# Steps without tiles in an order of their own; the running maximum and the row scatters moved up in tile steps

## The edit

The loop of steps now begins at step 2. What steps -2 to 1 did is written out ahead of it on each engine, as an opening for group 0 and `window(0)` and `window(1)`, in an order of its own. There the turns, the decay turn, the maximum's turn and the router's turn go into the PSUM banks that tiles use later. Loads get a new order; weight halves 12 to 15 are split in slots 0 to 3 of step 2. In tile steps the scan (`cummax`) goes from slot 3 to slot 2, `head_var` before the second half of the list steps, and the scatters ahead of the add of their slot and of the reciprocal roots in slot 3.

```diff
-SPLIT = {(-2, 7): (0,), (-1, 1): (1,), (-1, 2): (2,), (-1, 4): (3,), (-1, 6): (4,),
-         (0, 0): (5,), (0, 2): (6,), (0, 4): (7,), (0, 5): (8,), (0, 6): (9,), (0, 7): (10,),
-         (1, 0): (11,), (1, 2): (12,), (1, 4): (13,), (1, 6): (14,), (1, 7): (15,)}
+STEADY = 2
...
+        def turn_bank(g, h):
+            return HB[h] if g < STEADY + 2 else QB[h]
+
+        def decay_bank(g):
+            return YB if g < STEADY + 1 else A0
+
+        def max_bank(g):
+            return YB[:, 2 * P:3 * P] if g < STEADY + 1 else A1[:, 0:P]
+
+        def router_bank(g, h):
+            return [XB, YB][h] if g < STEADY else TB[h]
...
-            for t in range(-2, NG + 1):
+            for t in range(STEADY, NG + 1):
...
             load_c(0)
-            for half in range(3):
+            load_x_again(0)
+            for half in range(4):
                 load_w(half)
+            load_x(1)
+            load_k(1)
+            for half in range(4, 9):
+                load_w(half)
+            load_c(1)
+            load_x(2)
+            load_k(2)
+            for half in range(9, 13):
+                load_w(half)
...
+            store_x1(0)
+            for half in range(13, 2 * NE):
+                load_w(half)
+            load_x(3)
+            load_x_again(1)
+            load_c(2)
+            load_k(3)
+            store_x1(1)
+            load_c(3)
...
+            def middle(g):
+                cumsum(g)
+                decay_turn(g)
+                max_turn(g)
+
+            def window(w):
+                logd(w, (0, 1, 2))
+                if w > 0:
+                    ranks(w - 1)
+                scores(w, 0)
+                logd(w, (3,))
+                scores(w, 1)
+                if w == 0:
+                    turn(1, 0)
+                    turn(1, 1)
+                for b in range(G):
+                    values(w, b)
+                gates(w + 1)
+                middle(w + 1)
+                turn(w + 2, 0)
+                turn(w + 2, 1)
+                if w == 1:
+                    gates(3)
+                router_turn(w, 0)
+                router_turn(w, 1)
+                logits(w)
+
+            turn(0, 0)
+            turn(0, 1)
+            gates(0)
+            middle(0)
+            pe.wait_ge(s_cbf, 16)
+            window(0)
+            window(1)
...
             def tile_turn(i):
+                if i == 0:
+                    pe.wait_ge(s_rTc, 2 * STEADY)
...
-                    for half in SPLIT.get((t, j), ()):
-                        weights_high(half)
+                    if t == STEADY and j < 4:
+                        weights_high(12 + j)
...
+            def middle(g):
+                cummax(g)
+                rows_right(g)
+                max_token(g)
+
+            def window(w):
+                first = 2 + 5 * w
+                if w == 0:
+                    x_stats(1)
+                    x_moments(1)
+                else:
+                    slots_of(w - 1)
+                    for n in range(1, 5):
+                        meta(w - 1, n)
+                scores(w, 0, 0)
+                scores(w, 0, 1)
+                if w == 0:
+                    x_shift(1)
+                scores(w, 1, 0)
+                scores(w, 1, 1)
+                weights_low(first)
+                x_stats(w + 2)
+                x_moments(w + 2)
+                weights_low(first + 1)
+                for n in range(6):
+                    head_var(w, n)
+                weights_low(first + 2)
+                head_norm(w)
+                head_gamma(w)
+                x_shift(w + 2)
+                residual(w)
+                x1_stats(w)
+                x1_moments(w)
+                gates_biased(w + 1)
+                x1_shift(w)
+                log_forget(w + 1)
+                decay_in(w + 1)
+                middle(w + 1)
+                if w == 1:
+                    gates_biased(3)
+                weights_low(first + 3)
+                for n in range(14):
+                    router(w, n)
+                meta(w, 0)
+                weights_low(first + 4)
+
+            weights_low(0)
+            gates_biased(0)
+            log_forget(0)
+            decay_in(0)
+            middle(0)
+            weights_low(1)
+            window(0)
+            window(1)
...
-                    if j == 3 and m is not None:
-                        cummax(m)
...
+                    if j == 1 and w is not None:
+                        for n in range(6):
+                            head_var(w, n)
                     if j == 1 and listed:
                         for n in range(8, 16):
                             list_step(r, n)
-                    if j == 1 and w is not None:
-                        for n in range(6):
-                            head_var(w, n)
-                    if j == 2 and f is not None and t > -2:
+                    if j == 2 and m is not None:
+                        cummax(m)
+                    if j == 2 and f is not None:
                         x_moments(f)
...
             def step(t, w, m, f, r):
                 for j in slots(t):
                     i = tile_of(t, j)
+                    if j in (0, 1, 3) and r is not None:
+                        scatter(r, j)
...
+                    if j == 2 and r is not None:
+                        scatter(r, j)
                     if live(i - 2):
...
                         add(i - 2)
-                    if j < G and r is not None:
-                        scatter(r, j)
```

More of the change, by code:

```diff
@@ L409, in _ @@
             load_c(0)
-            for half in range(3):
+            load_x_again(0)
+            for half in range(4):
                 load_w(half)
-            def step(t, w, m, f, r):
[L414 to L433, removed]
+            load_x(1)
[7 more added lines that the diff above has]
+                load_w(half)
+            sp.dma_start(rows[SPARE:SPARE + P, :], pad_rows).then_inc(s_spare, 16)
+            sp.dma_start(out[NT:NT + P, :], pad_rows[:, 0:D]).then_inc(s_spare, 16)
+            store_x1(0)
[7 more added lines that the diff above has]
+            load_c(3)
+            def step(t, w, m, f, r):
+                if f is not None:
                     load_x(f)
@@ L442, in step @@
                         load_rows(i + 2)
-                    if j == 0 and t > 0 and f is not None:
+                    if j == 0 and f is not None:
                         load_k(f)
-                    if j == 1 and t > 1 and w is not None:
+                    if j == 1 and w is not None:
                         load_x_again(w)
-                    if j == 3 and t >= 0 and f is not None:
+                    if j == 3 and f is not None:
                         load_c(m + 1)
@@ L464, in turn @@
                     pe.wait_ge(s_xn, g + 1)
-                if h == 0:
+                if g < STEADY + 2:
+                    after(pe, s_qk, 2 * (g - 1) + h + 1)
+                elif h == 0:
                     after(pe, s_u, 4 * (g - 1))
@@ L476, in turn @@
                     for j in range(CK):
-                        mm = pe.transpose(QB[h][:, (2 * b2 + j) * P:(2 * b2 + j + 1) * P],
+                        mm = pe.transpose(turn_bank(g, h)[:, (2 * b2 + j) * P:(2 * b2 + j + 1) * P],
                                           xin[:, 2 * h + b2, j * P:(j + 1) * P], ident)
@@ L482, in gates @@
                 pe.wait_ge(s_k[g % 2], 16 * (g // 2 + 1))
-                after(pe, s_lgc, g - 1)
+                after(pe, s_lgc, min(g - 1, 1) if g < STEADY + 2 else g - 1)
                 after(pe, s_csb, g)
@@ L503, in decay_turn @@
                 pe.wait_ge(s_ax, g + 1)
[L504 to L507, removed]
+                if g < STEADY + 1:
+                    after(pe, s_mm, g)
+                    after(pe, s_rTc, 2 * (g - 1))
+                else:
+                    after(pe, s_u, 4 * (g - 1) + 2)
+                    after(pe, s_sq, 4 * (g - 1) + 2)
+                    after(pe, s_qk, 2 * (g + 1))
+                pe.transpose(decay_bank(g)[:, 0:P], at[:, :, :].rearrange("p b j -> p (b j)"), ident).then_inc(s_lt, 1)
             def max_turn(g):
                 pe.wait_ge(s_scan, g + 1)
-                after(pe, s_u, 4 * (g - 1) + 3)
-                after(pe, s_sq, 4 * (g - 1) + 3)
-                pe.transpose(A1[:, 0:P], ms[:, :], ident).then_inc(s_mt, 1)
+                if g < STEADY + 1:
+                    pe.wait_ge(s_lA, g + 1)
+                else:
+                    after(pe, s_u, 4 * (g - 1) + 3)
+                    after(pe, s_sq, 4 * (g - 1) + 3)
+                pe.transpose(max_bank(g), ms[:, :], ident).then_inc(s_mt, 1)
             mask = cbf[:, B_MASK:B_MASK + P].unsqueeze(1).to_broadcast([P, NH, P])
@@ L521, in logd @@
                     pe.wait_ge(s_mm, g + 1)
-                    after(pe, s_rTc, 2 * g)
-                    pe.wait_ge(s_qk, 2 * min(g + 2, NG))
+                    if g < STEADY:
+                        after(pe, s_u, 4 * g)
```

(96 more changed lines are left out.)

## The computation

```python
x = x + xattn(layernorm(x), ctx, ctx)
x = x + ffn(layernorm(x))

# xattn, per head (4 heads of 64)
cs = cumsum(log_sigmoid(fg)); log_D = tril(cs - cs.T) + ig
D = exp(log_D - max(log_D))
C = (q @ k.T / sqrt(64)) * D
h = C / (max(abs(sum(C)), exp(-max(log_D))) + 1e-6) @ v
out = layernorm_per_head(h) * outnorm_scale

# ffn
probs = softmax(x @ router_w.T); w, e = top_k(probs, 2); w = w / sum(w)
out = sum over the two experts of w * (gelu(x @ w1[e]) @ w2[e])
```

## Baseline

| | before |
|---|---|
| time, median of 3 runs | 792.86 us (792.09 to 793.83) |
| the profiled execution's own time | 791.85 us |
| its span | 790.1 us |
| mean granted TensorE clock | 0.961 |
| PE busy | 630.3 us (80%) |
| DVE busy | 376.4 us (48%) |
| ACT busy | 344.6 us (44%) |
| POOL busy | 264.3 us (33%) |
| DMA | 68.14 MB, mean 86 GB/s |

### Its profile

The page is one execution under the profiler, slowest core; times in us unless marked ns, Lnnn a source line. Parts: engine busy times, 40 slices in busy tenths (PEclk is TensorE's granted clock), DMA queues, the critical chain, the costliest instruction groups (busy, mean ns, idle before and its releaser), DMA issues.

```text
span 790.1 us, 19005 instructions
## 1 busy us (share of the span) xinstructions
PE 630.3 (80%) x5885; PEld 492.7 (62%) x5885; DVE 376.4 (48%) x1132; ACT 344.6 (44%) x686; POOL 264.3 (33%) x198
## 2 busy tenths in 40 slices
PE   4392791591798699968997899699978999999994
PEld 3261660561766576747775667477657778777783
DVE  1538437336338343743474336544835544444441
ACT  3423532431454444535452544345443455554442
POOL 0204118117016422552255224522543523232232
PEclk9999999999999889998999899989989999999998
DMA  9796112111323242314232321232242532323221
GB/s 307 266 365 243 56 40 80 41 67 62 95 73 78 51 99 52 92 42 108 52 99 42 81 62 37 53 71 68 42 95 49 113 72 44 53 45 50 49 36 21
DMA packets 44233, 68.14 MB, mean 86 GB/s; under 512 B 4832, under 2 KB 35808, under 8 KB 44000
## 3 DMA queue, kind: packets, MB, share of 16 engines
q1 hardware_dynamic: 30848, 49.09, 19.8%
q0 software_dynamic: 13296, 17.83, 13.4%
HBM read 44.89 MB, written 23.35 MB: 86 GB/s over the span
## 4 chain that ended last, share of the span: by engine, by line
PE 56%; issue 15%; POOL 12%; DVE 6%; ACT 5%; DMA 4%; SPq 1%; another core or an unknown queue 0%; DVEq 0%; POOLq 0%; ACTq 0%
PE bank L663 11%; PE bank L649 7%; PE bank L651 6%; PE bank L664 6%; PE bank L650 6%; PE bank L490 5%; POOL rows L1344 5%; PE bank L560 4%; POOL out L1354 3%; POOL hrs L1331 2%; PE bank L545 2%; PE bank L532 2%; PE bank L588 2%; PE bank L612 2%; DMA rows<-rowb,slot 2%
## 5 line engine op out<-in xcount | busy, mean ns | idle before, releaser
L649 PE MATMUL bank<-xT,wall 128*128 128x128 f16 x1136 | 215.1, 223 | 8.0 <-issue 5.8
L650 PE MATMUL bank<-xT,wall 128*128 128x128 f16 x1136 | 215.2, 223 | 0.0
L651 PE MATMUL bank<-xT,wall 128*128 128x128 f16 x1136 | 215.1, 223 | 0.0
L663 PE MATMUL bank<-wall,ffn 128*128 x568 | 203.0, 395 | 4.3 <-DVE yo L1185 3.1
L1354 POOL DMA_INDIRECT out<-yo,dst x71 | 114.0, 1606 | 244.3 <-DVE yo L1185 214.6
L817 ACT ACTIVATE ffn<-bank 128x512 f32<-128x512 f32 x142 | 84.6, 596 | 195.4 <-PE bank L651 187.8
L1179 DVE TENSOR_TENSOR gl<-ffn 128x512 f16<-128x512 f32 x94 | 65.0, 692 | 157.6 <-ACT ffn L817 84.4
L649 PEld LDWEIGHTS bank<-xT,wall 128*128 x1136 | 114.5, 101 | 29.5 <-issue 15.8
L650 PEld LDWEIGHTS bank<-xT,wall 128*128 x1136 | 113.1, 100 | 1.2
L651 PEld LDWEIGHTS bank<-xT,wall 128*128 x1136 | 113.0, 99 | 1.2
L664 PE MATMUL bank<-wall,gl 128*128 x376 | 106.0, 282 | 0.0
(11 more groups left out here) (139 smaller groups left out, 889.7 us busy)
## 6 DMA issues: line engine op xcount, KB each, us to landing
wall<-in_w SPq DMA_DIRECT2D x15, 1024.0 KB, 10.9
xrow<-rows SPq DMA_DIRECT2D x71, 130.0 KB
xin<-in_x SPq DMA_DIRECT2D x8, 512.0 KB, 3.9
kT<-in_ctx_t SPq DMA_DIRECT2D x8, 512.0 KB, 3.9
ctn<-in_ctx SPq DMA_DIRECT2D x8, 512.0 KB, 4.6
xres<-in_x SPq DMA_DIRECT2D x8, 512.0 KB, 4.8
out<-xres SPq DMA_DIRECT2D x8, 512.0 KB
rows<-in_const_pad SPq DMA_DIRECT2D x9, 130.0 KB, 10.7
```

Source lines behind the costliest of these rows:

```text
L649: pe.matmul(o, hi, xT[i % XT][:, c, :], start=(c == 0), stop=False)
L650: pe.matmul(o, hi, xT[i % XT][:, CK + c, :], start=False, stop=False)
L651: mm = pe.matmul(o, lo, xT[i % XT][:, c, :], start=False, stop=(c == CK - 1))
L663: pe.matmul(YB[:, :], gh[q][:, m4, :], weights(i, w, 2 * D), start=(a == 0 and m4 == 0), stop=False)
```

## On the chip

Change in run time: -7.5%.

The kernel took 733.68 us (median of 3 runs, 730.98 to 734.66) against 792.86 us before: a ratio of 0.9246 (95% interval 0.9204 to 0.9287), 59 us less.

A forecast was written before the change was run, and what follows sets the result against it. TensorE was taken to wait on chains through ScalarE, VectorE and GpSimd up to the first tile, then for fetched rows and the scan. 792.9 - 28 (first tile) - 12 (tile steps) gave about 753 us, range 733 to 774.

The forecast's parts named there:

- Group 0's mask matmul at about 26 us instead of 44: Opening: scan, maximum and mask matmul of group 0 follow directly, so the matmul comes near 26 us, a gain of 18.
- Two windows: Opening: each still holds a VectorE chain, about 50 us each against 55.3 and 60.5; group 2 near 127 us, 33 earlier.
- Four weight pieces in step 2: Step before the first tile: four weight pieces move into it and give back about 5 us.
- 28 us at the first tile: Net gain forecast up to the first tile, after the weight pieces give back about 5 us.
- 12 us in the tile steps: Tile steps: scatters and maximum come earlier; half of 29.7 us of TensorE waits credited, some possibly lost to clock; 12 us.
- 29.7 us of waits: Four tile steps before the change: TensorE waited 21.9 us for fetched rows and 7.8 us for the scan.
- the next wait: Tile steps: another wait comes up behind the removed ones, so only half of 29.7 us was credited.
- a lower granted clock: Tile steps: some of the credited gain may return as a lower granted clock; no separate size given.
- the way to a slower kernel: Weight pieces prolong the pre-tile step by 4 x 4 us, windows gain nothing, adds stall TensorE: near 800 us; slower 0.06.

## Looking back

### Why the prediction was right in direction and short in size

The main cause first. The kernel became 59 us faster mainly because two waits of TensorE on other engines' program order were taken away. In the tile steps (3 to 7) the rows of a group are scattered before GpSimd turns to the roots of slot 3, which wait for VectorE's statistics: with the scatters alone put back behind the adds and roots the kernel took 760.0 us instead of 733.7. In the opening group 0 no longer waits for group 1: with the two coupled again, and the second weight piece with them, it took 746.2 us. The opening by itself, with the tile steps as before, brought 792.3 us down to 774.1.

The forecast was 753 us. The measured 733.7 us lie 0.7 us inside the lower end of its range, and that they lie inside is luck, for one term of the sum, that of the tile steps, was too small by 25 us.

Point by point:

- *Group 0's mask matmul at about 26 us instead of 44, because the scan no longer stands behind a weight piece and group 1's statistics.* It came at 26.45 us. Right in mechanism and size, and it carried through: coupling the groups again moved that matmul by 15.2 us and the time by 12.6.
- *Two windows (the stretches written out for groups 0 and 1) of about 50 us each, group 2 at 127 us.* They took 50.4 and 55.2 us, group 2 came at 132.0. The second window saved 5.3 us, half of what I had put down for it. No run takes the windows apart (their order, the loads, the banks), so why they gained these 10 us and not more is open.
- *Four weight pieces in step 2, at whose end the first tiles come, give back about 5 us.* Step 2 became 4.8 us longer. That is a net figure: with the scatters and VectorE's order of before in it, step 2 was 9.8 us longer than in the kernel before.
- *28 us at the first tile.* It was 23.8 us, the second window's shortfall.
- *12 us in the tile steps: half of 29.7 us of waits, the rest lost to the next wait and to a lower granted clock.* (Half is 14.9, so some 3 us were left for the clock.) This is the term that failed: steps 3 to 7 became 37.3 us shorter, three times as much. The 29.7 us left out a third line of the same list, a wait of the same transpose of 5.5 us that is put down to another engine; with it the waits for rows and scan were 35.2 us. The next wait did come up behind them, 15.3 us in steps 3 to 5, so the net of these waits was 19.9 us, and I had that mechanism right. All of TensorE's idle time in the five steps fell by 24.6 us. The other 12.8 us are matmuls that ran faster: I had the clock's sign wrong.

On the opening: this stood ahead of group 0's scan on VectorE before, and pushed it to 32.20 us:

```profile
25.66 2.28 DVE L960 SCALAR_TENSOR_TENSOR wall<-wall 128x2048 f16<-128x2048 f32 x1
27.86 1.40 DVE L897 BATCH_NORM_STATS2 st<-xin 128x6 f32<-128x256 f32 x4
```

And the scan after:

```profile
24.59 0.42 DVE L1103 TENSOR_TENSOR_SCAN ms<-bank,cst 128x128 f32<-128x128 f32 x1 [0.49 <-PE bank L527]
```

On the clock: matmul for matmul, steps 3 to 7 had 12.8 us less busy time than before (321.9 against 334.7 us). Busy time by stretch of step 6 in the kernel before (columns: stretch, length, PE, PEld, DVE, ACT, POOL, granted clock, DMA's share, GB/s):

```profile
462.41:535.00 72.59, 62.96 (x640) 48.55 (x638) 37.40 (x125) 34.21 (x73) 29.15 (x21) 0.95 0.25 51
```

And step 6 of the changed kernel:

```profile
420.80:483.27 62.47, 60.36 (x641) 46.64 (x639) 37.09 (x126) 34.09 (x73) 28.06 (x21) 1.00 0.27 57
```

Before, this step held a wait of 6.0 us for rows and its mean granted clock was 0.95; after, it holds no wait over 0.7 us and the clock stayed at 1.00. What such a wait does shows in step 4 of the changed kernel. Timeline of PE ahead of the 5.16 us wait and behind it:

```profile
304.12 0.22 PE L682 MATMUL bank<-xT,wall 128*128 128x128 f16 x1
304.18 0.22 PE L683 MATMUL bank<-xT,wall 128*128 128x128 f16 x1
...
312.22 0.31 PE L683 MATMUL bank<-xT,wall 128*128 128x128 f16 x1
312.32 0.31 PE L684 MATMUL bank<-xT,wall 128*128 128x128 f16 x1
312.43 0.31 PE L682 MATMUL bank<-xT,wall 128*128 128x128 f16 x1
```

Starts are 0.06 us apart ahead of it and 0.10 to 0.11 behind it, and the granted clock from 312.1 to 317.0 us was 0.50, the 1.2 GHz level, after 0.95 from 302 to 312. So this wait cost its own length and then some 5 us of matmuls at half pace. From kernel to kernel the two go together: the matmuls of steps 3 to 7 took 334.7 us at a mean granted clock of 0.93 before, 331.1 at 0.94 with the scatters put back, 321.9 at 0.97 in the changed kernel, and 320.4 at 0.98 where the root of the next x was also moved out of the way. Within one step it is less regular. With that root moved (715.4 us for the kernel), step 4 ran at 1.00 and its matmuls took 64.6 us instead of 68.3; but step 3 ran at 0.95 instead of 0.98 and took 67.7 instead of 65.3, behind waits of under 2 us, and of the 11.0 us by which steps 3 to 5 became shorter only 1.4 were faster matmuls. The Trainium skill, page "TensorE: Matmul & The Clock Gate", section "What's actually happening", says that the throttled state is the default and that activity releases it, and its section "HAM oscillation — how this bites in real kernels" describes waits between stretches of matmuls after which the next stretch starts cold. The trace agrees in pace and in level. I had forecast the other way, that some of the gain would return as a lower clock; no row of before had shown that.

Why the waits went is plain from GpSimd's order. Before, the last two scatters stood behind both reciprocal roots, the second of which waited 5.8 us for VectorE, and behind an add. Step 3 before, on GpSimd:

```profile
259.18 1.04 POOL L1311 TENSOR_TENSOR rs<-ve,mhalf 128x4 f32<-128x4 f32 x1
266.05 0.57 POOL L1315 TENSOR_SCALAR ve<-mv 128x4 f32<-128x4 f32 x1 [5.82 <-DVE mv L920]
266.70 1.04 POOL L1318 TENSOR_TENSOR rs<-ve,mhalf 128x4 f32<-128x4 f32 x1
267.93 1.66 POOL L1354 DMA_INDIRECT out<-yo,dst  x1 [0.18 <-issue]
269.89 0.99 POOL L1344 DMA_INDIRECT rows<-rowb,slot  x1 [0.30 <-issue]
271.19 0.97 POOL L1344 DMA_INDIRECT rows<-rowb,slot  x1 [0.30 <-issue]
```

The fetch of the next tile's rows waited for them on SyncE, and TensorE for the fetch:

```profile
274.41 0.34 SPq L395 DMA_DIRECT2D xrow<-rows  x1
277.13 0.69 PE L612 MATMUL bank<-cst,xrow 128*128 128x128 f32 x2 [5.57 <-DMA xrow<-rows]
```

With the scatters put back alone the wait for rows returned in all five steps, 26.6 us in sum. The move of the scan (the running maximum) is the smaller part: with it and the head variances put back on VectorE the kernel took 741.8 us. The scan's 7.8 us of waits returned there, but the waits for the tile's copy fell by 8.6 us, and the longer steps show as 8.0 us of slower matmuls, half of them in step 3 (granted clock 0.93 instead of 0.98), not as longer waits. Why the clock fell more often there is open.

What I had named as the way to a slower kernel did not come. That way was four weight pieces that prolong the step ahead of the first tile by 16 us, windows that gain nothing, and adds that stall TensorE behind scatters. Each piece did take 1.9 us of ScalarE and 2.3 us of VectorE, but the step grew by 4.8 us; the windows gained 5.0 and 5.3 us; and the adds that now stand behind scatters did not hold TensorE: its waits for `yo` were 1.7 us in steps 3 to 7, against 1.8 before in the same output matmuls.

### What to carry to other kernels

On an engine that runs its program in order, put what others wait for ahead of what itself waits: the scatters were ready, and stood behind a root that was not. After such a move look at what has been pushed back; here one root behind four scatters and an add left TensorE 15.3 us of waits; moved out of the way together with the shift that needs it, it left 5.5 us, and the kernel gained 18.3 us (15.3 by the traces). Price a wait of TensorE that ends in matmuls at its length plus the slow matmuls behind it, read from a step that has such a wait, and add up all waits of one instruction, also those that the list puts down to another engine.

### What the runs showed of the hardware that was not expected

The mean granted clock of a whole run misleads here. It fell from 0.961 to 0.901 while the kernel became faster. Busy time and granted clock of the first expert matmuls before (stretch, length, busy us of PE, PEld, DVE, ACT, POOL, clock, DMA's share, GB/s):

```profile
204.70:206.20 1.50, 1.50 (x16) 1.49 (x14) 0.00 (x0) 0.60 (x1) 0.00 (x0) 1.00 0.25 76
```

And after:

```profile
180.90:183.40 2.50, 2.50 (x24) 2.46 (x25) 0.07 (x1) 0.29 (x1) 0.00 (x0) 0.50 0.22 54
```

The record says 1.00 in the one and 0.50 in the other, but in both these matmuls start 0.10 to 0.11 us apart and show 0.31 us each, the pace of the half level; from 206.4 us before and 186.0 us after they start 0.06 us apart. The values matmuls of the opening, too, took 7.09 us for 32 at a recorded 1.00 (110 us, before) and at a recorded 0.50 (143 us, after). The trace of before has its first entry on the clock at 206.3 us, full speed, just where the pace doubles; that of after has its first at 72.2 us. Ahead of the first entry the view gives 1.00. So the record of the kernel before does not show the low level in its opening, and the pace of matmuls is the safer witness. In the runs with the groups coupled again one execution recorded 0.974 and took 750.1 us while the three others recorded 0.90 and took 745.4 to 747.1 us.
